# Expert blocks' closing sections: the first norm's scaling and the gate's tie products moved from GpSimd to VectorE

**Trace summary.** How to read it: one execution, slowest core, us unless ns; L and a number is a source line. 1 busy time by engine, 2 the same in 40 slices (tenths; PEclk the granted TensorE clock), 3 DMA queues, 4 the chain that set the end, 5 groups by cost and what they waited for, 6 DMA issues and landing times.

```text
span 3960.6 us, 67966 instructions
## 1 busy us (share of the span) xinstructions
PE 3276.8 (83%) x24402; PEld 1895.5 (48%) x24402; DVE 2859.1 (72%) x8303; ACT 1944.0 (49%) x3667; POOL 850.0 (21%) x685
## 2 busy tenths in 40 slices
PE   4676766388898898987999999999579798898986
PEld 3665656122225243255776767777322225234255
DVE  4978888688885867624786867777689884876822
ACT  2322332068784765842333333333158674774842
POOL 2222222110110201001554545445210110200001
PEclk7777777699999999998999999999689999999998
DMA  3010110200010000000000000000200000010000
GB/s 62 1 33 0 33 33 1 62 17 20 1 32 6 15 23 1 2 1 33 1 1 1 1 1 1 1 1 1 62 17 15 7 30 8 5 32 1 2 1 22
DMA packets 65618, 58.12 MB, mean 15 GB/s; under 512 B 15040, under 2 KB 49152, under 8 KB 65280
## 3 DMA queue, kind: packets, MB, share of 16 engines
q1 hardware_dynamic: 65280, 53.78, 5.1%
HBM read 41.03 MB, written 12.19 MB: 13 GB/s over the span
## 4 chain that ended last, share of the span: by engine, by line
PE 57%; DVE 25%; ACT 6%; issue 5%; SPq 2%; DMA 2%; PEld 1%; POOL 1%; PEldq 0%; DVEq 0%; another core or an unknown queue 0%; ACTq 0%; POOLq 0%
DVE mpart L1182 10%; PE ps L1249 8%; PE ps L1610 6%; PE ps L1366 6%; PE ps L1377 5%; PE ps L1638 5%; PE ps L1237 5%; PE ps L1167 5%; DVE work L652 4%; DVE best L649 3%; PE ps L1624 3%; PE ps L1521 3%; ACT probs L1351 2%; PE ps L561 2%; PE ps L1525 1%
## 5 line engine op out<-in xcount | busy, mean ns | idle before, releaser
L1182 DVE TENSOR_REDUCE mpart<-ps 128x1 f32<-128x512 f32 x2048 | 1256.5, 679 | 193.1 <-PE ps L1167 180.0
L1351 ACT ACTIVATE probs<-ps 128x512 f32<-128x512 f32 x2048 | 1112.6, 597 | 442.5 <-PE ps L1237 397.7
L1249 PE MATMUL ps<-probs,v_aug 128*32 128x256 f32 x8192 | 667.8, 399 | 21.0 <-ACT attT L1343 11.6
L1167 PE MATMUL ps<-k_op,q_op 62*128 62x512 bf16 x2048 | 424.3, 411 | 169.6 <-DVE mpart L1182 131.9
L1237 PE MATMUL ps<-q_op,k_op 64*128 64x512 bf16 x2048 | 410.8, 398 | 86.7 <-SPq L150 40.8
L1666 ACT ACTIVATE c_p<-ps,c_shift 128x128 f32<-128x128 f32 (+7 forms) x256 | 190.3, 743 | 528.9 <-DVE c_shift L1710 528.9
L1415 DVE SCALAR_TENSOR_TENSOR src<-ps,wt,src 128x128 f32<-128x128 f32 x512 | 144.1, 344 | 418.7 <-PE ps L1377 418.7
L1237 PEld LDWEIGHTS ps<-q_op,k_op 64*128 64x128 bf16 x2048 | 99.0, 93 | 531.7 <-ACT probs L1351 401.8
L1756 POOL TENSOR_TENSOR c_p<-c_p,c_rec 128x128 f32<-128x128 f32 (+7 forms) x256 | 293.2, 1147 | 265.7 <-DVE c_rec L1717 265.0
L1249 PEld LDWEIGHTS ps<-probs,v_aug 128*32 128x32 f32 x8192 | 164.6, 109 | 313.8 <-issue 226.7
L1638 PEld LDWEIGHTS ps<-c_pT,c_v 128*128 128x128 f32 x2304 | 286.4, 192 | 56.9 <-issue 49.0
(11 more groups left out here) (233 smaller groups left out, 4692.5 us busy)
## 6 DMA issues: line engine op xcount, KB each, us to landing
q_op<-q_dram SPq DMA_DIRECT2D x384, 32.0 KB
v_win<-v_dram SPq DMA_DIRECT2D x32, 320.0 KB, 7.2
q_dram<-q_part SPq DMA_DIRECT2D x24, 256.0 KB, 2.1
k_op<-k_dram SPq DMA_DIRECT2D x64, 48.0 KB
v_dram<-v_tok SPq DMA_DIRECT2D x4, 512.0 KB, 3.6
f_w<-in_L_ffn_w SPq DMA_DIRECT2D x2, 1024.0 KB
k_op<-k_dram SPq DMA_DIRECT2D x64, 32.0 KB
q_op<-sh SPq DMA_DIRECT2D x128, 4.0 KB, 1.8
```

The source lines that it names most:

```text
L1167: pe.matmul(PS[:, MAX_AT + (i + r) % MAX_BANKS, :], q_op[rows, 2 * u + p, qt * P:(qt + 1) * P], k_op[rows, u, half * HALF:(half + 1) * HAL ...
L1182: dve.tensor_reduce(mpart[:, col:col + 1], PS[:, MAX_AT + (i + r) % MAX_BANKS, :], AX, ALU.max).then_inc(F["mxd"], 1)
L1249: ins = pe.matmul(PS[32 * h:32 * h + 32, 6, cols], v_aug[:, kt, u, :], probs[:, g % 2, h, cols], start=(kt == 0 and part == 0), stop=(kt = ...
L1351: act.activation(probs[:, g % 2, h, :], PS[:, i % SCORE_BANKS, :], ACT.Exp, scale=scale).then_inc(F["p"], 1)
```

**Timings so far.**

- time, median of 3 runs: 3955.47 us
- lowest and highest run: 3943.3 and 3963.16 us
- the profiled execution: 3962.56 us, its span 3960.6 us
- granted TensorE clock, mean: 0.908
- TensorE (PE) busy: 3276.8 us, 83%
- VectorE (DVE) busy: 2859.1 us, 72%
- ScalarE (ACT) busy: 1944.0 us, 49%
- GpSimd (POOL) busy: 850.0 us, 21%
- chain that ended last: PE 57%, DVE 25%, ACT 6%, issue 5%, POOL 1%

**Reference program.**

```python
def _rmsnorm(x, w):
    var = jnp.mean(x * x, axis=-1, keepdims=True)
    return w * (x * jax.lax.rsqrt(var + EPS_NORM))
...
logits = x_flat @ gate_w
probs = jax.nn.sigmoid(logits)
_, sel = jax.lax.top_k(probs, TOP_K)          # TOP_K = 2, a tie goes to the lower expert
w_topk = jnp.take_along_axis(probs, sel, axis=1)
w_topk = w_topk / (jnp.sum(w_topk, axis=-1, keepdims=True) + 1e-06)
```

**Patch.** In the closing sections the eight tiles of the first norm are each scaled by their root and the norm's weight in one operation on VectorE, where GpSimd did two passes over each half of four tiles. The gate's two tie products (ties times a lower-triangle mask, then added to the wins) run on VectorE there, by the same code. The norm's mean and root stay on GpSimd, now a function of their own. In the batches' sections (`spare` is not set) GpSimd still does all of it.

```diff
-        def scaled_pool(pool):
+        def first_root_pool(pool):
             pool.wait_ge(F["ss"], NT)
             pool.tensor_scalar(rs[:, :], ss[:, :], 1.0 / P, RMS_EPS, ALU.mult, ALU.add).then_inc(F["sd"], 1)
             root_pool(pool, rs[:, :], F["sd"], 1).then_inc(F["rs"], 1)
+
+        def scaled_pool(pool):
             pool.wait_ge(F["rs"], 1)
             for c in range(2):
                 tiles, shape = slice(4 * c, 4 * c + 4), [P, 4, P]
...
-        def tied_pool(pool):
+        def tied(eng):
             tf, bf = ties[:, :, :].rearrange("p a b -> p (a b)"), beats[:, :, :].rearrange("p a b -> p (a b)")
-            pool.wait_ge(F["sel"], 2)
-            pool.tensor_tensor(tf, tf, lower[:, :], ALU.mult).then_inc(F["sel"], 1)
-            pool.wait_ge(F["sel"], 3)
-            pool.tensor_tensor(bf, bf, tf, ALU.add).then_inc(F["sel"], 1)
+            eng.wait_ge(F["sel"], 2)
+            eng.tensor_tensor(tf, tf, lower[:, :], ALU.mult).then_inc(F["sel"], 1)
+            eng.wait_ge(F["sel"], 3)
+            eng.tensor_tensor(bf, bf, tf, ALU.add).then_inc(F["sel"], 1)
...
             elif kind == "moments":
                 norm_moments(dve, b, c)
+            elif kind == "scaled" and spare:
+                dve.wait_ge(F["rs"], 1)
+                for j in tiles:
+                    dve.scalar_tensor_tensor(src[:, j, :], src[:, j, :], rs[:, j:j + 1], f_n1[:, :], ALU.mult,
+                                             ALU.mult).then_inc(F["nrm"], 1)
+            elif kind == "tied" and spare:
+                tied(dve)
...
                     if tail:
+                        first_root_pool(pool)
                         scaled_pool(pool)
...
                     if tail:
-                        tied_pool(pool)
+                        tied(pool)
...
                 batch(B - 1, True, False)
-                scaled_pool(pool)
-                tied_pool(pool)
+                first_root_pool(pool)
                 final_roots_pool(pool)
                 end_section(pool, "pool", first + 1 + B)
```

**Outcome.** New time over old: 0.9964, so close to no change.

| | before | after |
|---|---|---|
| time, median of 11 runs each | 3954.46 us | 3939.79 us |
| lowest and highest run | 3943.3 and 3964.2 us | 3931.77 and 3947.8 us |
| the profiled execution's span | 3960.6 us | 3941.6 us |
| GpSimd busy | 850.0 us | 836.5 us |
| VectorE busy | 2859.1 us | 2868.5 us |

The ratio after to before is 0.9964, with a 95% interval of 0.995 to 0.9978. That is 14.2 us (8.7 to 19.8) less, about 0.4%.

A forecast was written before the change was run, and what follows sets the result against it. The prediction took the serial chain in the two closing sections as the bound: 4.5 us each, 9 us for both, plus 1 us for the clock, from 3955.5 gives 3945 us, 8 times in 10 between 3931 and 3961.

The forecast's parts named there:

- The scaling: Norm in each closing section: eight VectorE operations, about 2.3 us, replace GpSimd's four passes of 4.84 us; 3.2 us gain per section.
- fewer transposes are left there: Behind the norm's last tile: only one TensorE transpose is left, not four (1.12 us together); 0.8 us less.
- The tie products: Gate in each closing section: two VectorE operations, 1.4 us, replace GpSimd's 2.60 us; with hand-overs saved, 1.3 us gain per section.
- The clock, the step that failed: TensorE ahead of the transposes: idle time shrinks some 2 us, so part of the gate's products run at full clock; 1 us gain.
- within 0.5%: Whole kernel: the predicted case that the time stays within 0.5% of the time before; chance 0.84.
- The way to a slower time: Clock elsewhere: two 99 us slices fall from 0.9 to 0.7, each costing 16 us, to about 3978 us; slower by over 0.5%: 0.04.

**Why the time fell by 8 us that are shown and a few that are not.**

The main cause of the measured gain is the serial chain of the two closing sections: GpSimd's four passes over the first norm's rows and its two tie products stood alone on it, and on VectorE they are shorter. From the first transpose of the heads' result to the first expert sum, the closing stretch, each closing section took 32.8 us before and 28.8 us after, 8.0 us less for both. Putting 4.3 us of idle work back on that chain in each section took the whole gain away (ratio 0.9999, interval 0.999 to 1.0007); the same work placed where VectorE waited for the logits left it (ratio 0.997, interval 0.9958 to 0.9981).

- **The scaling.** The prediction was that eight single VectorE operations of about 2.3 us, with TensorE following tile by tile, would replace four GpSimd passes of 4.84 us, 3.2 us for each section. That held: the eight took 2.19 us, and the chain from the root's end to the gate's first product 3.35 us less. Of this 0.65 us came behind the last tile, from its end to the gate's first product (1.85 us before, 1.20 us after), where 0.8 us were forecast because fewer transposes are left there. With the scaling alone moved, the kernel was 5.5 us faster (2.0 to 9.5), and its two closing stretches together 6.9 us shorter. How much of this comes from the engine and how much from one operation in place of two passes was not measured apart.
- **The tie products.** Predicted were two operations of 0.69 us for a pair of 2.60 us, 1.3 us for each section. The chain lost 1.22 us. With the tie products alone moved, the two closing stretches were 1.4 us shorter and the kernel 0.8 us faster, which isn't told from nothing. That GpSimd is the slower of the two is also what the Trainium skill says (GPSIMD Engine Reference, section Engine selection: about twice as slow for operations of two inputs); this case's trace gives 1.26 against 0.69 us, 1.8 times.
- **The clock, the step that failed.** The prediction gave 1 us of gain to TensorE's clock, because its idle time ahead of the transposes would shrink by some 2 us and part of the gate's products could then run at the full clock. The idle time did shrink, from 6.89 to 4.76 us. But in both kernels the clock fell to 1.2 GHz about 4.8 us after the last product of the output projection, which after the change is just as the transposes began, and the gate's sixteen products took 3.58 us as before. At the other end it worked against the change: in the second section the clock came back 4.5 us after the start of the gate's count before (3886.14 to 3890.65 us) and 5.7 us after it now (3866.58 to 3872.26 us). So more of the first eight expert products ran at 1.2 GHz: they took 6.03 us in place of 5.45, 0.58 us more, and 0.54 us more in the first section. The clock took 1.1 us where 1 us was expected as gain.
- **The sum.** 3.35 + 1.22 - 0.58 = 3.99 us in the second section by its rows, and 4.02 us in the first by its stretch, 8.0 us for both, where the prediction had 9 + 1 = 10. The measured 3939.79 us is 5 us below the predicted 3945 us and lies in its range and within 0.5%. That it lies so near is in part luck: the range was 30 us wide, three times the gain, the clock's term had the wrong sign, and some of the 14.2 us measured isn't explained.
- **What is more than 8 us.** The ratio says 14.2 us (8.7 to 19.8), and the same kernel timed again 10.7 us (6.3 to 15.4). The spans of the first two profiles differ by 19.0 us. Outside the two closing stretches the changed kernel's own span was 3884.0 us in one profile and 3895.1 us in another, and the kernel before had 3895.0 us. So 11 of the 19 us were a difference that one kernel also shows against itself, and 8.1 of the 11 us had arisen before the first changed instruction ran, where the granted clock differed. That a small part of the surplus belongs to the change, by way of the clock in other sections, is neither shown nor excluded: the timings of the whole change all lie above 8 us, and the interval of the first doesn't hold it, while those of its two parts (5.5 and 0.8 us) add up to less.
- **The way to a slower time** that was named, a lower granted clock in two slices elsewhere, did not show: the mean clock was 0.908 before and 0.914 after, and no slice that had 0.9 before had less after. The slices were read as lying between 0.7 and 0.9; two of them had less, 0.62 and 0.68 in the kernel before.

**What to carry to other kernels.**

Work stands at its full price on the chain of a section that runs alone, even on an engine that is idle for most of the program, as GpSimd was here (busy 21%); there, give it to the engine that does it fastest, in pieces that let the next engine follow. Measure a gain of a few microseconds on the stretch that was changed, and check it by putting the same time back, since the whole program's time can differ from itself by more. And price the clock by the rows: an earlier start of TensorE's work needn't bring the full clock forward by as much. Here, counted from the first transpose of the heads' result in the second section, the gate's count came 4.57 us earlier and the full clock 3.4 us.

**What the runs showed of the hardware that was not expected.**

The half clock that began ahead of the gate took one of two lengths in both closing sections of all these profiles: about 20.4 us in the kernel before, with the tie products alone moved, and with the time given back, or about 17.0 us with the scaling alone moved, with the whole change, and with the same idle work off the path. So moving work up by 1.22 us could be worth less than that: with the tie products alone moved the half clock kept its 20.4 us, and 0.52 us of the 1.22 us remained in the first section and 0.86 us in the second.
